# Splitting three of seven block products of the second feed-forward matrix product once more by Strassen's algorithm

## The edit

The block products become A11, S1, S2, A22, S3, A12, S4 in this order. In every pass but the first, A22, A12 and S4 are each split into seven products of 8 matmuls of 256 columns (`product2_split`), which go alternately into two PSUM banks; VectorE adds each partial result into x before TensorE may go on in that bank. VectorE adds S1 and S3 into two blocks of x each, where before PSUM kept the sums. The four sums of h for a split product are made on GpSimd for A22 and A12 (`split_sums`) and on VectorE for S4. GpSimd makes the seven weight matrices of each split product once, during the first pass, and stores them in DRAM; they are loaded in two entries, D (1 MB) and E (0.75 MB). In FB the store of the first two finished tiles moves from A22 to S3.

```diff
--- before.py
+++ after.py
...
+
+
+def in_split(kind, c, name):
+
+    return name in SPLIT and (kind, c) != ("FA", 1)
+
+
 ENTRY, ENTRIES = {}, []
 for _kind, _c in ORDER:
...
+            for _n, _name in enumerate(PRODUCTS):
+                ENTRY[_kind, _c, _name] = len(ENTRIES)
+                if in_split(_kind, _c, _name):
+                    ENTRIES += [("D", SPLIT.index(_name)), ("E", SPLIT.index(_name))]
+                else:
+                    ENTRIES.append(("P", _n))
 
 STEPS = (
...
-PRODUCTS = ("A11", "S1", "A12", "S2", "S3", "A22", "S4")
-BANK = {"A11": ("A", (0, 2)), "S1": ("Y", (0, 1)), "A12": ("A", (1, 3)), "S2": ("A", (0, 2)),
-        "S3": ("A", (0, 2)), "A22": ("A", (0, 2)), "S4": ("Y", (0, 1))}
-BLOCK = {"A11": (0, 0), "S1": (1, 1), "A12": (0, 0), "S2": (0, 1), "S3": (1, 1), "A22": (1, 0), "S4": (0, 1)}
-OPENS = ("A11", "S1", "A12")
+BANK = {"A11": ("A", (0, 2)), "S1": ("Y", (0, 1)), "S2": ("A", (0, 2)), "A22": ("A", (1, 3)),
+        "S3": ("A", (0, 2)), "A12": ("Y", (0, 1)), "S4": ("A", (1, 3))}
+BLOCKS2 = {"A11": ((0, 0),), "S1": ((1, 1), (0, 1)), "S2": ((0, 1),), "A22": ((1, 0),),
+           "S3": ((1, 1), (1, 0)), "A12": ((0, 0),), "S4": ((0, 1),)}
+OPENS = ("A11", "S1", "A22", "A12", "S4")
...
+    def split_of(name):
+
+        i, j = {"A22": (1, 1), "A12": (0, 1), "S4": (0, 0)}[name]
+        if name == "A12":
+            free = [quarter(1, 1, 0, 0), quarter(1, 1, 0, 1), quarter(1, 1, 1, 0)]
+        else:
+            free = [s3[:, 0, 0:8], s3[:, 0, 8:16], s3[:, 1, 0:8]]
+        return {"a11": quarter(i, j, 0, 0), "a12": quarter(i, j, 0, 1), "a21": quarter(i, j, 1, 0),
+                "a22": quarter(i, j, 1, 1), "s1": free[0], "s2": free[1], "s4": free[2],
+                "s3": quarter(i, j, 1, 0)}
...
+            elif what == "D":
+                e.wait_ge(dD[k], 80)
+                e.dma_start(out=big_f8[:, s * 8192:(s + 1) * 8192], in_=w2d[k, :, 0:8192]).then_inc(dW2[n % 3], 16)
+            elif what == "E":
+                e.wait_ge(dD[k], 80)
+                e.dma_start(out=big_f8[:, s * 8192:s * 8192 + 6144], in_=w2d[k, :, 8192:14336]
+                            ).then_inc(dW2[n % 3], 16)
...
+                n = ENTRY[kind, c, name]
+                if in_split(kind, c, name):
+                    u0 = [ring.again(b0) for _ in range(4)][3]
+                    half = ring.again(b1)
+                    u1 = ring.again(b1)
+                    e.wait_ge(full[b1], half)
+                    load_entry(n + 3)
+                    n += 1
+                    if kind == "FA" or name != "S4":
+                        e.wait_ge(full[b0], u0)
+                else:
+                    u0 = ring.again(b0)
+                    u1 = ring.again(b1)
+                    e.wait_ge(full[b1], u1)
+                if kind == "FA" or name not in ("S3", "S4"):
+                    load_entry(n + 3)
                 if q == 0 and hooks(kind, c):
                     ln_read(*hooks(kind, c))
-                if kind == "FB" and name == "A22":
+                if kind == "FB" and name == "S3":
                     store(tile(0, 1), free, b0, u0)
                     store(tile(1, 1), free, b1, u1)
-                    load_entry(ENTRY[kind, c] + q + 3)
+                    load_entry(n + 3)
                 if kind == "FB" and name == "S4":
-                    store(tile(0, 0), free, b0, u0)
-                    store(tile(1, 0), free, b1, u1)
+                    store(tile(0, 0), free, b1, u1)
+                    store(tile(1, 0), free, b0, u0)
                     if c + 2 < NU:
                         for i in range(UT):
                             e.wait_ge(dO[x_sem(c, i)], 16 * (c // 2 + 1))
                             load_x(c + 2, i)
-                    load_entry(ENTRY[kind, c] + q + 3)
+                    load_entry(n + 3)
 
...
+        def product2_split(kind, c, name):
+
+            ring, free, full, ps = {"A": (A, freeA, fullA, pA), "Y": (Y, freeY, fullY, pY)}[BANK[name][0]]
+            br, bw = BANK[name][1]
+            n = ENTRY[kind, c, name]
+            m2 = state["ff2"] - 1
+            made, at = {"A22": (g_s, 8 * m2), "A12": (g_s, 8 * m2 + 4), "S4": (v_i, 4 * m2)}[name]
+            lhs = split_of(name)
+            if name == "S4":
+                e.wait_ge(v_s, 8 * state["ff2"] + 8)
+            steps2 = (("p1", "a11", br, 0, 0), ("p2", "a12", bw, 0, 1), ("p6", "s2", br, 0, 2),
+                      ("p5", "s1", bw, 1, 3), ("p7", "s3", br, 0, 4), ("p3", "s4", bw, 1, 5),
+                      ("p4", "a22", br, 0, 6))
+            need = {"p6": 2, "p7": 4, "p3": 3}
+            for what, side, b, half, m in steps2:
+                if m == 0 or m == 4:
+                    k = n + m // 4
+                    e.wait_ge(dW2[k % 3], 16 * (k // 3 + 1))
+                if what != "p5":
+                    u = ring.again(b)
+                    if u > 1:
+                        e.wait_ge(free[b], u - 1)
+                if what in need:
+                    e.wait_ge(made, at + need[what])
+                r = (n + m // 4) % 3
+                for fc in range(8):
+                    mm = e.matmul(ps[b][:, half * 256:(half + 1) * 256], lhs[side][:, fc, :], W2D_(r, m % 4, fc),
+                                  start=(fc == 0 and what in ("p1", "p2")), stop=(fc == 7),
+                                  skip_group_check=True)
+                if what != "p2":
+                    mm.then_inc(full[b], 1)
...
+            def into(t, q0, q1, ps, free, b, u, done):
+
+                for f, fb, fu in marks(last[t, q] for q in range(q0, q1) if (t, q) in last):
+                    e.wait_ge(f[fb], fu)
+                xt = X_(c, t)[:, q0 * 256:q1 * 256]
+                m = e.scalar_tensor_tensor(xt, ps, 0.5, xt, ALU.mult, ALU.add)
+                if done:
+                    m.then_inc(free[b], 1)
+                for q in range(q0, q1):
+                    last[t, q] = (free, b, u)
+
...
+            def add_split(name):
+
+                ring, free, full, ps = {"A": (A, freeA, fullA, pA), "Y": (Y, freeY, fullY, pY)}[BANK[name][0]]
+                br, bw = BANK[name][1]
+                (i, k), = BLOCKS2[name]
+                t0, t1, q = tile(0, i), tile(1, i), 2 * k
+                for b, lo, hi, t, q0, q1 in ((br, 0, 256, t0, q, q + 1), (br, 0, 256, t0, q + 1, q + 2),
+                                             (bw, 256, 512, t1, q + 1, q + 2), (br, 0, 256, t1, q + 1, q + 2),
+                                             (bw, 0, 512, t0, q, q + 2), (br, 0, 256, t1, q, q + 1)):
+                    u = ring.again(b)
+                    e.wait_ge(full[b], u)
+                    into(t, q0, q1, ps[b][:, lo:hi], free, b, u, True)
...
-            for pair in range(2):
-                add("A12", pair)
-                e.wait_ge(v_s, m0 + 5 + pair)
-                e.tensor_tensor(A_(0, 1, pair), A_(0, 1, pair), A_(0, 0, pair), ALU.subtract).then_inc(v_s, 1)
-            for pair in range(2):
-                add("S2", pair)
-            for pair in range(2):
-                add("S3", pair)
-            for pair in range(2):
-                add("A22", pair)
-            for pair in range(2):
-                add("S4", pair)
-            for pair in range(2):
-                for i in range(2):
-                    state["y_of"][c, tile(pair, i)] = [last[pair, i, 0], last[pair, i, 1]]
+            add("S2", 0)
+            s4(0)
+            add("S2", 1)
+            added("A22")
+            s4(1)
+            if in_split(kind, c, "S4"):
+                m1 = 4 * (state["ff2"] - 2)
+                v = split_of("S4")
+                e.wait_ge(v_s, m0 + 8)
+                e.tensor_tensor(v["s1"], v["a21"], v["a22"], ALU.add).then_inc(v_i, 1)
+                e.wait_ge(v_i, m1 + 1)
+                e.tensor_tensor(v["s2"], v["s1"], v["a11"], ALU.subtract).then_inc(v_i, 1)
+                e.wait_ge(v_i, m1 + 2)
+                e.tensor_tensor(v["s4"], v["a12"], v["s2"], ALU.subtract).then_inc(v_i, 1)
+                e.tensor_tensor(v["s3"], v["a11"], v["a21"], ALU.subtract).then_inc(v_i, 1)
+            added("S3")
+            added("A12")
+            added("S4")
...
+            m = [k for k in ORDER if k[0] != "AT"].index((kind, c)) - 1
+            at = 8 * (m - 1)
+            s1_done = Y.used(0) + 1, Y.used(1) + 1
+            a22_done = A.used(1) + 4
+            for name in ("A22", "A12"):
+                v = split_of(name)
+                if name == "A22":
+                    e.wait_ge(v_s, 8 * m + 6)
+                    e.wait_ge(fullY[0], s1_done[0])
+                    e.wait_ge(fullY[1], s1_done[1])
+                else:
+                    e.wait_ge(fullA[1], a22_done)
+                e.tensor_tensor(v["s1"], v["a21"], v["a22"], ALU.add).then_inc(g_s, 1)
+                e.wait_ge(g_s, at + 1)
+                e.tensor_tensor(v["s2"], v["s1"], v["a11"], ALU.subtract).then_inc(g_s, 1)
+                e.wait_ge(g_s, at + 2)
```

(173 more changed lines are left out.)

## The program it belongs to

```python
def ffn(x, W1, b1, W2, b2):
    Wq1, Wq2 = _quantize(W1), _quantize(W2)      # -1, 0, 1
    h = relu(einsum('bsd,fd->bsf', x, Wq1) + b1) # 4096 wide
    return einsum('bsf,df->bsd', h, Wq2) + b2

x = x + 0.5 * ffn(layernorm(x))
x = x + attention(layernorm(x))
x = x + 0.5 * ffn(layernorm(x))
```

## Where the time went without the edit

| | us |
|---|---|
| time, median of 3 runs (2225.1 to 2227.53) | 2226.36 |
| span of the profiled execution, slowest core (others from 2214.3) | 2228.2 |
| PE busy | 2105.3 (94%) |
| DVE busy | 1299.3 (58%) |
| ACT busy | 650.6 (29%) |
| POOL (GpSimd) busy | 223.6 (10%) |
| DMA, share of the chain that ended last | 5% |
| one GpSimd sum of 128x1024 f32 (L1590) | 2.36 |

### Its profile

One profiled execution on the slowest core, in us unless ns is written; L12 is line 12 of the kernel. 1 busy time (PEld: TensorE's weight loads), 2 busy tenths in 40 slices (PEclk: granted clock), 3 DMA queues, 4 the chain that ended last, 5 costly groups with the idle time before them and its releaser, 6 DMA issues.

```text
span 2228.2 us, 39688 instructions; the slowest of 8 cores (2214.3 to 2228.2 us)
## 1 busy us (share of the span) xinstructions
PE 2105.3 (94%) x13332; PEld 1288.6 (58%) x13332; DVE 1299.3 (58%) x2086; ACT 650.6 (29%) x1481; POOL 223.6 (10%) x108
## 2 busy tenths in 40 slices
PE   0789799999999999999999989999999999999989
PEld 0334375746675475744758457664857457564474
DVE  2597764737745565645656477465756467472453
ACT  4872140403231231402314033222404024130240
POOL 2005710002100110001000021001100011000100
PEclk9999999999999999999999999999999999999999
DMA  9999565564655535563355646555655625563133
GB/s 313 296 201 269 159 207 177 161 201 138 175 162 170 175 116 173 166 196 123 100 168 177 195 155 178 166 171 171 166 168 159 226 83 160 181 179 118 39 100 114
DMA packets 181026, 376.05 MB, mean 169 GB/s; under 512 B 16800, under 2 KB 121376, under 8 KB 160544
## 3 DMA queue, kind: packets, MB, share of 16 engines
q1 hardware_dynamic: 179440, 364.97, 53.1%
q0 software_dynamic: 528, 6.29, 2.1%
q10 hardware_dynamic: 864, 2.24, 0.4%
HBM read 325.21 MB, written 56.62 MB: 171 GB/s over the span
## 4 chain that ended last, share of the span: by engine, by line
PE 88%; DMA 5%; DVE 3%; issue 2%; SPq 2%; ACT 1%; DVEq 0%; ACTq 0%
PE pA L884 23%; PE pA L804 22%; PE pY L884 9%; PE pY L804 9%; PE pA L915 5%; PE pA L901 5%; PE pY L931 3%; PE pY L963 3%; PE pA L963 2%; PE pA L782 2%; DMA big<-w1t 1%; DMA rg<-w1b 1%; PE pA L851 1%; PE pA L766 1%; SPq L512 1%
## 5 line engine op out<-in xcount | busy, mean ns | idle before, releaser
L884 PE MATMUL pA<-big,hb 128*128 128x512 fp8e4 x2400 | 525.5, 379 | 1.3 <-DVE x L1267 1.3
L1473 ACT ACTIVATE s<-pA,b_sb 128x256 f32<-128x256 f32 x720 | 301.9, 470 | 673.1 <-PE pA L804 667.8
L884 PEld LDWEIGHTS pA<-big,hb 128*128 128x128 bf16 x2400 | 234.9, 98 | 278.1 <-issue 1.7
L1204 DVE TENSOR_TENSOR hb<-pY,s 128x512 bf16<-128x512 f32 x240 | 165.2, 688 | 197.5 <-ACT s L1473 91.3
L804 PE MATMUL pA<-rg 128*128 128x256 f16 x1920 | 232.1, 273 | 5.7 <-ACT s L1473 3.1
L804 PEld LDWEIGHTS pA<-rg 128*128 128x128 fp8e4 x1920 | 185.7, 98 | 35.7 <-issue 9.7
L804 PE MATMUL pA<-big,rg 128*128 128x256 f16 x1536 | 182.4, 274 | 8.3 <-DMA rg<-w1b 5.5
L1590 POOL TENSOR_TENSOR big<-big,b2h 128x1024 f32<-128x1024 f32 x32 | 75.5, 2362 | 945.0 <-DVE xm L1048 934.3
L804 PE MATMUL pA<-xa,rg 128*128 128x256 f16 x1344 | 161.2, 277 | 8.6 <-DMA xa<-lnx 7.1
L804 PEld LDWEIGHTS pA<-big,rg 128*128 128x128 fp8e4 x1536 | 149.9, 98 | 32.3 <-issue 12.7
L1419 ACT ACTIVATE lnv<-mv,eps_t 128x1 f32<-128x1 f32 x96 | 28.2, 294 | 468.3 <-DVE mv L1023 468.3
(11 more groups left out here) (138 smaller groups left out, 2364.3 us busy)
## 6 DMA issues: line engine op xcount, KB each, us to landing
big<-w2s SPq DMA_DIRECT2D x105, 1024.0 KB, 5.5
rg<-w1b SPq DMA_DIRECT2D x360, 128.0 KB, 3.5
rg<-w1q SPq DMA_DIRECT2D x120, 384.0 KB, 3.5
big<-w2t SPq DMA_DIRECT2D x16, 1024.0 KB, 9.9
rg<-w1q SPq DMA_DIRECT2D x120, 128.0 KB, 2.4
lnx<-ym SPq DMA_DIRECT2D x56, 256.0 KB, 2.3
big<-wv_d SPq DMA_DIRECT2D x14, 1024.0 KB, 5.9
big<-w1t SPq DMA_DIRECT2D x12, 1024.0 KB, 26.8
```

The lines of the kernel that those rows point to most:

```text
L884: m = e.matmul(ps[b][:], lhs[:, fc, :], W2S_(n % 3, fc), start=(fc == 0 and name in OPENS), stop=(fc == 15), skip_group_check=True)
L1204: e.tensor_tensor(h, ps[b][:].rearrange("p (s t) -> p s t", s=2), extra, ALU.add).then_inc(free[b], 1)
L1473: m = e.activation(dst[:, s], pA[b][:, s * 256:(s + 1) * 256], func, bias=b1_sb[:, fc:fc + 1])
```

## On the chip

Change in run time: +10.5%.

The changed kernel took 2459.72 us against 2226.36 us: 1.1046 times as long, 95% interval 1.1031 to 1.1061. It is 233 us slower, where 2242 us were forecast, some 16 more than before, and a range up to 2270 us was given. In some runs the cores of one die had a lower granted clock; all times and ratios here leave these runs out.

A forecast was written before the change was run, and what follows sets the result against it. The prediction took TensorE to bound the kernel and summed -37 us from the split products with waits of 20, 6, 4 and 24 us to +17 us: 2242 us, between 2208 and 2270, with 0.57 for slower by over 0.2%.

The forecast's parts named there:

- The step that failed: In each split pass, GpSimd's four sums, by 2.36 us each, just fit; no loss entered in the sum.
- 0.88 us saved for each split product: Second matrix product: a block product of 6.91 us becomes 56 short matmuls, 6.03 us; 42 times, 37 us saved.
- A12's 0.3 us: A12's first add stands behind S3's doubled adds: 0.3 us lost in each of 14 passes, 4 us in all.
- The wait for S4's weights: In FB, S4's first weights, loaded behind two stores, come late: 3 us lost in each of 8 passes, 24 us.
- The waits at A22 behind the operands of the later stage: VectorE's operands precede A22's adds: 2.8 us lost in each of 7 FB passes, about 1 in each of 6 FA.
- the waits that the forecast named: TensorE's waits at S4 for weights (24 us), at A22 (20 us in FB, 6 in FA) and at A12 (4 us).
- The sum of +17 us: Whole kernel: 37 us saved by short matmuls against waits of 20, 6, 4 and 24 us.

## Looking back

### Why the prediction was wrong

**The main cause: GpSimd's sums held up VectorE's, and the new short chain put TensorE behind VectorE.** Leaving out the eight sums of h that GpSimd makes in each split pass, and TensorE's waits for them, with all the rest kept, took the kernel from 2459.72 to 2310.20 us, about 150 of the 233 us. Moving these sums to VectorE gave 2335.26 us: VectorE had more to do, and the kernel was 124 us faster. Beside a GpSimd sum, VectorE's sum of 128x1024 with both inputs in SBUF took 2.42 us instead of 0.69, its sum of 128x2048 2.00 on average instead of 1.21 and a copy 1.24 instead of 0.42. VectorE works in order, so its adds of partial products came late; TensorE waited 5.9 us in each pass in the split product A12 and 4.3 on average in A22, against 0.2 and 1.4 without GpSimd's sums. That the short chain is needed for it is argued: with the new order but neither the split nor these sums the kernel took 2230.66 us, and GpSimd's sums beside unsplit products were not tried.

The Trainium skill states this rule, in "SBUF — State Buffer", "Who interferes with whom": a VectorE instruction with two inputs in SBUF, or in one of the fast modes that use both ports, and a GpSimd instruction that reads SBUF exclude each other, and the one that comes second waits in full. By that rule the trace agrees: VectorE's sums end about when GpSimd's sum beside them has ended and their own 0.6 us has passed, and the adds with one input in PSUM keep their 0.69 us while GpSimd is busy. In one place the measurement goes beyond it: while GpSimd made the split weights, a VectorE difference of 0.68 us took 10.43 and also waited for two GpSimd instructions that began after it.

**The step that failed.** The prediction priced GpSimd's sums on GpSimd alone, four by 2.36 us, and found that they just fit. They did, to some tenths of a microsecond: they took 2.1 to 2.9 us each, and TensorE did not wait for them. The step did not ask which other engine they would slow, and so the sum has no term for the 150 us. VectorE's times had been taken from the kernel before, where GpSimd rests in the second matrix product.

**The clock.** The prediction gave each wait its own length only. The granted clock fell in the long waits at A12 and A22 or just behind them and was 0.60 to 0.77 on average, a mixture of its two levels, over the 40 matmuls that followed: those behind A12's wait took 6.0 to 6.7 us, and 4.59 where only 0.2 us had been waited. The split products' matmuls were busy 340 us in all. With no wait in them, and A12's 0.2 us left out, the split products lasted 6.15 us (A22), 6.34 (A12) and 6.42 (S4), which makes 265 us for 42, so by this estimate 70 us or somewhat more are the clock's. The mean clock of the slowest core was 0.991 before, 0.951 after, 0.979 without GpSimd's sums.

**The gain was mis-sized.** The prediction said 0.88 us saved for each split product, 37 us in all, from the rate of the short matmuls in the first matrix product, 56 by 0.108 us. That rate was right between two waits, but S4 lasted 6.42 us instead of 6.03: its third and fifth partial product each start 1.88 us or so after the one two before, as two by eight matmuls take 1.73 us and the chain from the end of a partial product over VectorE's add of 0.42 us to the next one is longer. A12 lost 0.3 us in the same way and A22 0.1. The 265 us for 42, against 42 by 6.91, 290 us, unsplit, are a gain of 25 us. Even that was used up: without GpSimd's sums the split products were still busy 299 us, as the clock was low behind the waits that were left.

**The first pass was left out.** Making the split weights on GpSimd costs 36 us once (the new order with the weights made, and nothing split: 1.0172 of the kernel before, 1.014 to 1.0204; the new order alone: 1.0011, 0.9993 to 1.003). The prediction had no term for it. It is the same cause in the main: VectorE's operations were held for up to 11 us while GpSimd made them, and TensorE waited 20.7 us for VectorE there; how the rest comes about was not tried apart.

**What held, and what came out by luck.** The new order and the doubled adds were taken to cost nothing by themselves, and cost nothing: 2230.66 us. A12's 0.3 us measured 0.2 without GpSimd's sums.

The wait for S4's weights, which are loaded behind two stores in FB, the last feed-forward, was priced at 3 us in each of 8 passes; without GpSimd's sums TensorE waited 26.2 us for them, 3.3 in each. The figure is right, its parts are not: the load did not come after some 3.5 us of adds and stores and take 5.6. In one pass without GpSimd's sums it was issued 2.1 us after the end of S3, the product ahead of A12, and landed 7.8 us later, beside the stores. In the changed kernel the waits are 12.9 us: the load is issued just as A12's last 40 matmuls start (1090.76 and 1090.83 us in one pass), and these then take 6.58 us instead of 4.59.

The waits at A22 behind the operands of the later stage were priced at 26 us, 20 in FB and 6 in FA, the first feed-forward. Without GpSimd's sums they measured 20.1, but 16 in FA and 4 in FB, so the total came out near by luck. The prediction read one pass of each kind. In the kernel before, the operands of that FB pass start 0.4 us after the third product's end, and in the other six FB passes 0.5 to 2.9 us ahead of it; those of that FA pass start 2.7 us ahead of it, earlier than in any other.

So the direction was forecast from causes that are there, but they are the small part. (The sum of +17 us makes 2243 us, where 2242 was said.)

The sum as measured: about 150 us GpSimd's sums in the passes, with the clock that they cost; 36 us the weights' making; the other 47 us are about the waits that the forecast named (26, 20 and 3 us), with a gain of 25 us that the lower clock behind them took back. How much of the 150 us is waiting and how much the clock was not tried apart. By these figures the split would have lost even if GpSimd's work had cost nothing.

### What to carry to other kernels

Before work goes to GpSimd, list what VectorE runs at the same time: a sum on GpSimd can lengthen each VectorE operation that takes both inputs from SBUF, or copies, here from 0.69 to 2.42 us beside GpSimd sums of 2.1 to 2.9 us. An idle engine is free only if what it holds up is not what the bottleneck waits for. Where a change shortens the time that an in-order helper has before the bottleneck engine wants its result (here from a product of 6.9 us to a partial product of 0.9), price everything that stands ahead in the helper's queue. Add to each long wait of TensorE the matmuls behind it at the lower clock: here 4.59 us of them became 6.0 to 6.7 behind a wait of 5.9. Before a start time is taken from one pass, look at the others: here it moved by over 3 us between passes of one kind.

### What the runs showed of the hardware that was not expected

VectorE can be held through several GpSimd instructions, not only one: a difference that takes 0.68 us took 10.43 us while GpSimd made the split weights with its instructions back to back, and ended 0.6 us after GpSimd had come to a pause for a semaphore. Between instructions that wait for one another by semaphores, the two engines took turns: GpSimd's sums beside VectorE's took 2.38 to 2.91 us instead of 2.12. VectorE's adds of 128x512 with one input in PSUM kept their 0.69 us throughout.
